# GpSimd waits for the landing of every second group in a scatter of edge messages

### Which function is being tuned?

```python
def _L0_gnn_ref(feat, src, dst, iw, ow, gamma, beta, W_in, b_in, W_out, b_out, W_x2i, b_x2i, W_h2h):
    h = (feat - mean) * jax.lax.rsqrt(var + EPS) * gamma + beta
    feat_in = h @ W_in + b_in
    feat_out = h @ W_out + b_out
    a_in = jax.ops.segment_sum(feat_in[src] * iw[:, None], dst, num_segments=N)
    a_out = jax.ops.segment_sum(feat_out[dst] * ow[:, None], src, num_segments=N)
    a = jnp.concatenate((a_in, a_out), axis=1)
    xi = a @ W_x2i + b_x2i
    hh = h @ W_h2h
    ...  # gates from xi and hh give the new h

# 6250 nodes of 256 f32, 106250 edges sorted by dst
x = _layernorm(x + _L0_gnn_ref(...))
x = _layernorm(x + _L1_gnn_ref(...))   # one more weighted segment sum over the same edges, then @ weight
```

### What does the change do?

After it has issued the four DMAs of a group with an odd number, GpSimd waits until the transfers of that group have landed, and only then goes on to the next group. That holds for the main loop of the scatter, which has 208 groups and so 104 such waits. The count waited for is that of the group just issued: its slot's turn, times 16 for each of 4 DMAs.

```diff
             for g in range(NG_PLAIN):
                 pool.wait_ge(S["out_msg"], g + 1)
                 pool.wait_ge(S["out_carried"], g + 1)
                 scatter(g % RING, of_group(slot, g))
+                if g % 2:
+
+                    pool.wait_ge(S[f"sent{g % RING}"], (g // RING + 1) * 16 * CPG)
             with pool.If(general):
```

### What did one profiled run look like?

The page is one execution under the profiler, slowest core; times in us unless marked ns, Lnnn a source line. Parts: engine busy times, 40 slices in busy tenths (PEclk is TensorE's granted clock), DMA queues, the critical chain, the costliest instruction groups (busy, mean ns, idle before and its releaser), DMA issues.

```text
span 3461.3 us, 50940 instructions
## 1 busy us (share of the span) xinstructions
PE 2594.5 (75%) x12104; PEld 1929.2 (56%) x12157; DVE 1884.3 (54%) x4606; ACT 1061.7 (31%) x3137; POOL 2546.3 (74%) x2706
## 2 busy tenths in 40 slices
PE   5766777777677777669999999996766666656676
PEld 4545555444445555458888888543444444444565
DVE  7977843333333334457777777686344444444454
ACT  3344333333333333335555555562000000000022
POOL 6777677777777777777777777576777777777775
PEclk8888899999999999989999999998988887788899
DMA  5554344444444444468989899454333333333344
GB/s 164 159 150 120 105 157 155 157 154 159 158 156 154 158 157 154 141 220 287 288 286 291 285 286 287 147 169 136 104 100 101 105 104 105 104 103 104 110 138 119
DMA packets 275055, 565.51 MB, mean 163 GB/s; under 512 B 55583, under 2 KB 121110, under 8 KB 274771
## 3 DMA queue, kind: packets, MB, share of 16 engines
q0 software_dynamic: 119808, 329.02, 30.7%
q1 hardware_dynamic: 146304, 223.88, 20.4%
q10 hardware_dynamic: 8660, 9.41, 0.9%
HBM read 419.19 MB, written 142.88 MB: 162 GB/s over the span
## 4 chain that ended last, share of the span: by engine, by line
POOL 47%; PE 21%; issue 20%; DMA 6%; DVE 4%; ACT 1%; DVEq 1%; SPq 0%; POOLq 0%; ACTq 0%
POOL arena L618 23%; POOL messages L546 16%; PE ps L1143 10%; POOL arena L540 8%; PE ps L951 6%; DMA messages<-arena 4%; PE ps L1176 2%; DMA arena<-messages 2%; PE ps L1071 1%; DVE ps L1999 1%; DVE ps L1998 1%; ACT arena L728 1%; PE ps L1089 0%; PE ps L1104 0%; DMA arena<-in_x,arena 0%
## 5 line engine op out<-in xcount | busy, mean ns | idle before, releaser
L540 POOL DMA_INDIRECT arena<-in_x,arena x832 | 790.3, 950 | 293.8 <-issue 235.1
L546 POOL DMA_INDIRECT messages<-arena x832 | 808.9, 972 | 264.2 <-issue 229.3
L618 POOL DMA_INDIRECT arena<-x_table,wh x832 | 803.7, 966 | 263.9 <-issue 253.2
L1214 PE MATMUL ps<-arena 128*128 x2048 | 613.2, 456 | 372.0 <-SPq L494 371.9
L1214 PEld LDWEIGHTS ps<-arena 128*128 128x128 f32 x2048 | 447.0, 227 | 546.2 <-issue 476.1
L951 PE MATMUL ps<-arena 128*128 128x128 f32 x3328 | 457.9, 296 | 147.5 <-ACT arena L664 89.4
L951 PEld LDWEIGHTS ps<-arena 128*128 128x128 f32 x3328 | 433.7, 208 | 216.8 <-ACT arena L664 133.5
L728 ACT ACTIVATE arena<-ps,arena 128x256 f32<-128x256 f32 x832 | 325.8, 474 | 711.8 <-PE ps L1071 489.1
L2168 DVE TENSOR_TENSOR node_a<-node_a,ps 128x256 f32 x256 | 107.7, 421 | 600.2 <-PE ps L1214 597.6
L1071 PE MATMUL ps<-arena 128*128 128x256 f32 x1664 | 418.1, 397 | 17.7 <-issue 10.7
L664 ACT ACTIVATE arena<-arena 128x256 f32<-128x256 f32 x832 | 352.6, 494 | 223.1 <-DMA arena<-in_x,arena 223.0
(11 more groups left out here) (277 smaller groups left out, 2880.5 us busy)
## 6 DMA issues: line engine op xcount, KB each, us to landing
arena<-messages SPq DMA_DIRECT2D x464, 260.0 KB
arena<-in_x SPq DMA_DIRECT2D x304, 128.0 KB, 3.0
gate_rows<-arena SPq DMA_DIRECT2D x49, 384.0 KB, 3.0
arena<-gate_rows SPq DMA_DIRECT2D x49, 384.0 KB, 3.0
arena<-in_x,arena POOLq DMA_INDIRECT x832
messages<-arena POOLq DMA_INDIRECT x832, 2.5
arena<-x_table,wh POOLq DMA_INDIRECT x832, 2.8
arena<-in_x SPq DMA_DIRECT2D x48, 256.0 KB, 2.9
```

The lines of the kernel that those rows point to most:

```text
L540: nc.gpsimd.indirect_dma_start(out=big[:, s, j, 0:D], out_offset=None, in_=x, in_offset=bass.IndirectOffsetOnAxis(ap=ids[:, j:j + 1], axis ...
L546: nc.gpsimd.indirect_dma_start(out=messages, out_offset=bass.IndirectOffsetOnAxis(ap=ids[:, j:j + 1], axis=0), in_=big[:, s, j, :], in_off ...
L618: nc.gpsimd.indirect_dma_start(out=last_rows[:, (g + 1) % LAST_ROWS, j * D:(j + 1) * D], out_offset=None, in_=x1_table, in_offset=bass.Ind ...
L1214: last = nc.tensor.matmul(ps[g % LAST_SUMS][:, 0:D], last_hot[h][:, j, :], last_rows[:, bass.ds(k, 1), j * D:(j + 1) * D].rearrange("p o d ...
```

### What were the times without the change?

| what | value |
|---|---|
| median of 3 runs | 3459.01 us (3458.2 to 3463.18) |
| the profiled execution, its own time | 3463.02 us |
| its span | 3461.3 us |
| GpSimd (POOL) busy | 2546.3 us, 74% |
| TensorE (PE) busy | 2594.5 us, 75% |
| VectorE (DVE) busy | 1884.3 us, 54% |
| ScalarE (ACT) busy | 1061.7 us, 31% |
| share of POOL in the chain that ended last | 47%, of which the scatter's L546 16% |
| scatter DMAs, L546 | 832, from 428.3 to 1495.0 us |

### What was predicted before the run?

The prediction took GpSimd's DMA issue, one each 1.26 us, to bound the scatter. It summed 3459 + 165 for 104 waits - 5 for absorbed small waits = 3619 us, range 3580 to 3670 us.

### Faster or slower?

Change in run time: +7.0%.

The changed kernel takes 3701.88 us (median of 8 runs, 3697.26 to 3707.4) against 3458.61 us before: 243.3 us more, a ratio of 1.0702 with a 95% interval of 1.069 to 1.0713. It is slower, as forecast, but 82.9 us above the forecast of 3619 us and outside the range of 3580 to 3670 us.

The account below looks back on a forecast made before the run.

Parts of the forecast that it names:

- GpSimd's issues set the pace of the scatter: In the scatter, GpSimd issues 832 DMAs, one each 1.26 us, making 1048 us of the stage's 1067.
- 19 us of small waits: In the scatter before the change, about 19 us of the stage's 1067 are left beside GpSimd's issues.
- 104 pauses go to the end in full: The next stage starts only when all messages have landed, so the scatter's added length reaches the end: 165 us.
- the ring would have groups ready after each pause: At each new wait, three further groups can be ready in the ring, so producers add no wait of their own.
- For the mean I take a landing of 2.75 us: At each of 104 waits in the scatter, the group's fourth DMA was taken to land after 2.75 us on average.
- The term of one wait: In the scatter, landing 2.75 us plus 0.1 us to go on, less 1.26: 1.59 us each, 165 us for 104.
- a quiet stretch at the end of the scatter (2.47 us): Near the scatter's end, 2.47 us from last issue to copy: at least 1.21 us more per wait, 126 us in all.
- two landings of 2.93 and 3.54 us from the middle: Mid-scatter, where other queues load node rows and store gates, these landings would make each wait cost 1.67 to 2.28 us.
- a few of the 19 us of small waits fall into the new ones, say 5: In the scatter, some existing small waits are absorbed by the new waits, taking 5 us off the added time.

### Why the prediction had the direction right and the size wrong

**What was right.** The prediction said that GpSimd's issues set the pace of the scatter, one DMA each 1.26 us, with only 19 us of small waits in 1067 us, so that 104 pauses go to the end in full. In the profiled executions the scatter grew by 240.8 us, 2.5 us more lie in the wait behind its last group, and the span grew by 238.3 us; the medians of all runs differ by 243.3 us. It also said that the ring would have groups ready after each pause. In 101 of the 102 waits where the landing can be read, GpSimd goes on 0.24 us after VectorE starts on the same landing, so the engines that fill the ring add next to nothing. The main cause of the slowdown is the landing for which GpSimd now stands still: the fourth issue of an odd group and the next issue are 3.59 us apart in the mean where 1.26 us were needed, and 104 x (3.59 - 1.265) = 242 us. With 104 waits at the same places, but each on the group before, whose transfers had landed when GpSimd came to the wait, the kernel took 3461.34 us, a ratio of 1.0006 (0.9996 to 1.0015): the wait instructions are free, the standing still is the loss.

**The step that failed: "For the mean I take a landing of 2.75 us".** The term of one wait was 2.85 us, made of a landing of 2.75 us and 0.1 us for GpSimd to go on. It measured 3.59 us in the mean: 3.34 us of landing and 0.24 us to go on. That is 0.74 us off, 77 us over 104 waits, of which the landing has 0.59 us, or 61 us, and the restart most of the rest. The 2.75 us was put together from a quiet stretch at the end of the scatter (2.47 us), two landings of 2.93 and 3.54 us from the middle, and the median of 2.5 us over all 832 DMAs. The same piece of the chain of the kernel before, from 990 to 1060 us, held a third landing, also behind an odd group:

```profile
1025.09 3.45 DMA messages<-arena
```

The three have a mean of 3.31 us, close to what the waits were to cost. But the landings are not one population. In the kernel before, the even groups land in 2.46 us and the odd groups in 3.28 us (medians), because SyncE's loads of 128 KB and its gate store of 384 KB fall on the fourth issue of the odd groups; the pieces from the middle were ordinary odd groups, and the quiet value was an odd group at the very end, past the last node tile and gate store. The change waits after odd groups alone, so an average over both was the wrong price.

**What shows it.** With the same 104 waits after the even groups the kernel took 3611.03 us, 152.6 us above the kernel before instead of 243.3, with issues 2.76 us apart across a wait instead of 3.59. With the waits after the odd groups but SyncE's loads and gate stores in the scatter cut to 16 of 128 rows, the odd groups landed in 2.49 us and the kernel took 3624.72 us in one run, 77.2 us below the change. With the transfers cut and no waits, the time was 3459.48 us in one run, that of the kernel before (3458.61 us): the slow landings were there before the change, hidden behind 4 slots of ring.

**The step "a few of the 19 us of small waits fall into the new ones, say 5".** The 19 us came from 1.26 us for each issue; with the measured 1.265 us they are 15.5 us. Of these 4.1 us did stand behind the odd groups and went into the new waits, but between all other issues the 11.4 us grew to 16.5 us with the change. So instead of a gain of 5 us there was a loss of 1 us. Together 77 + 5 + 1 = 83 us, against the 82.9 us by which the forecast fell short.

**The undisturbed landing, and the shared engines.** The Trainium skill, page "DMA: Bandwidth & Descriptors", section "Anatomy of one DMA — SWDGE (gpsimd) path", gives a DMA issued by GpSimd a fixed cost of about 2.0 us, mostly until the write is confirmed in its target, plus bytes / 436e3 us. For the 133,120 bytes of one issue (128 rows of 260 f32) an estimate by that page of the Trainium skill is 2.0 + 0.31 = 2.3 us. The undisturbed landings here, 2.46 us, agree roughly. The section "Rules for kernel authors" of the same page of the Trainium skill says that DMAs spread over SyncE, ScalarE and GpSimd still run on the same 16 DMA engines and interleave; the runs fit that, as odd groups landed in 3.34 us with SyncE's full transfers beside them and in 2.49 us with an eighth of their rows, though they do not show which shared part was the busy one. The same section of the Trainium skill advises, for a DMA that is to overlap with compute, to wait on its semaphore late; here waits on the group just issued cost 243.3 us, and as many waits at the same places on the group before cost nothing that could be measured.

### What carries over to other kernels?

An engine whose issue sets the pace pays a wait for its own transfer with the landing and the time to go on, less one issue distance, each time; here that was 1.5 us after even groups and 2.3 us after odd ones. A wait on the group before was free, as its landing (2.46 us) fits under the four issues in between (5.06 us). To price such a wait, take the landings at the very places where it will stand: a median over all DMAs of a line hides that every second group lands late under SyncE's traffic. A copy or load that already waits for the same semaphore in the kernel before measures that landing for every group, and a slow landing that a ring hides is worth nothing until something waits for it.

### What was not expected?

The profile names VectorE's copy as the releaser of GpSimd in 95 waits (244.8 us), though both were released by the same landing; the copy just started 0.24 us earlier. GpSimd took those 0.24 us more than VectorE to go on from the same semaphore, as steadily in the quiet waits when they stood after the even groups (1011.96 to 1012.20 us in that run) as in the disturbed ones. What of the 0.24 us is the semaphore and what is GpSimd's own next instructions is open.

With pauses in the scatter TensorE's granted clock fell, though its work was the same. The stretches of the scatter, before and after (TensorE busy, weight loads, VectorE, ScalarE, GpSimd, granted clock, DMA share, GB/s):

```profile
428.28:1495.92 1067.64, 767.27 (x3798) 523.15 (x3849) 426.76 (x998) 339.81 (x879) 808.94 (x832) 0.96 0.46 153
```

```profile
426.80:1735.19 1308.39, 865.26 (x3798) 580.73 (x3849) 425.46 (x998) 345.36 (x881) 812.24 (x832) 0.87 0.37 125
```

Before the change TensorE was busy for 72% of the scatter, with it for 66%. The mean granted clock went from 0.96 to 0.87 and the same 3798 matmuls were busy for 98 us longer (865.26 against 767.27 us). That lies off the path: GpSimd went on 0.24 us after the landing was seen in 101 of 102 waits, so its groups were still ready.
